# Scan layer of a four-layer image network on Trainium2: the first chunk's time steps made inside the convolution, the gate projected in the last chunk

### What is the reference?

```
xz = in_proj(groupnorm(x)); xin, z = split(xz)          # 256 + 256 channels
xc = silu(depthwise_conv3x3(xin) + conv_b)
for each of 4 directions k (row order, column order, and both reversed):
    dts, B, C = x_proj[k](xs[k]);  dt = softplus(dt_proj[k](dts) + bias[k])
    h = h * exp(dt * A) + (dt * u) * B                   # a scan over 4096 positions, 16 states
    y[k] = sum over states of h * C  +  D[k] * xs[k]
y = layernorm(sum over k of y[k], put back in place) * norm_g + norm_b
x = x + out_proj(y * silu(z))
```

### Which lines change?

The two matmuls that make the rows of chunk 0 are issued after the convolution's second chunk, and the two that make its time steps after the third. ScalarE makes the softplus of chunk 0 after its SiLUs of the third chunk, with one more switch of its function table to and from, and VectorE its part after the depthwise convolution of the fifth. The first four loads of B wait for the convolution's chunks that read the same part of XN, and the first drives wait for the depthwise convolution's end.

The gate z is projected from the image X instead of from its normalised copy: the weights are multiplied by the normalisation's scale (WZS), and the part of the mean is taken off as a bias. The 16 matmul pieces are issued one per state of the scan's last chunk, and ScalarE copies each out of its bank with the bias. After the scan ScalarE applies SiLU in eight operations of 1024 elements; the second normalisation of the image is gone.

The diff (the removed inner functions, which equal the new ones of the outer level, are cut):

```diff
@@ -98,7 +98,7 @@
 
         WK = sb("WK", P); WQV = sb("WQV", 2 * P); WO0 = sb("WO0", P)
         FW0 = sb("FW0", 4 * P); FW1 = sb("FW1", 4 * P)
-        WZ2 = sb("WZ2", 2 * P); WX1 = sb("WX1", P); TAP2 = sb("TAP2", 9 * P); TC2 = sb("TC2", 9); WO2 = sb("WO2", 2 * P)
+        WZ2 = sb("WZ2", 2 * P); WZS = sb("WZS", 2 * P); WX1 = sb("WX1", P); TAP2 = sb("TAP2", 9 * P); TC2 = sb("TC2", 9); WO2 = sb("WO2", 2 * P)
         XP2 = sb("XP2", KDIR * 2 * 40); DTW2 = sb("DTW2", KDIR * 2 * P)
         DTB2 = sb("DTB2", KDIR * 2); AN2 = sb("AN2", KDIR * 2 * SN)
         TAP3 = sb("TAP3", 9 * P); TAPU3 = sb("TAPU3", 3 * P)
@@ -386,6 +386,7 @@
         conv_done = sample_sem("conv_done"); conv_act = sample_sem("conv_act")
         px_frame = sample_sem("px_frame"); px_made = sample_sem("px_made"); px_copied = sample_sem("px_copied")
         dw_done = sample_sem("dw_done"); dw_act = sample_sem("dw_act")
+        z_scaled = sample_sem("z_scaled"); z_shift = sample_sem("z_shift"); z_copied = sample_sem("z_copied")
         z_proj = sample_sem("z_proj"); z_act = sample_sem("z_act")
         y_mean = sample_sem("y_mean"); y_cent = sample_sem("y_cent"); y_sq = sample_sem("y_sq")
         y_var = sample_sem("y_var"); y_rstd = sample_sem("y_rstd"); y_norm = sample_sem("y_norm")
@@ -437,6 +438,8 @@
                             e.wait_ge(S.rows_stored, 16 * (i // 8 + 1))
                         if i >= 4:
                             e.wait_ge(S.drive, 2 * (i - 4) + 2)
+                        else:
+                            e.wait_ge(conv_done, 2 * i + 2)
                         load(S.BW, S.b_loaded, i, 0)
                     if i >= 1:
                         if i >= 5:
@@ -559,6 +562,7 @@
                 sum_dt(0, 0)
                 sum_dt(0, 1)
                 make_du(0)
+                e.wait_ge(dw_act, NCH)
                 for u in range(3):
                     make_drive(u)
                 for u in range(S.units):
@@ -646,7 +650,7 @@
                     frame(3)
                     for j in range(NCH):
                         e.wait_ge(y_norm, j + 1)
-                        e.wait_ge(z_act, 2 * NCH)
+                        e.wait_ge(z_act, j + 1)
                         nc.gpsimd.tensor_tensor(Y2[:, :, ch(j)], Y2[:, :, ch(j)], Z2[:, :, ch(j)], MUL).then_inc(y_gated, 1)
                 if LAYERS > 3:
                     e.wait_ge(y_gated, NCH)
@@ -813,35 +817,42 @@
                     return r
                 tail(1, project)
 
+            def rows2(g, h):
+
+                if h == 0 and g:
+                    e.wait_ge(S2.dt_steps, 4 * g)
+                k = g // NCH
+                o = S2.like(bank(6), g)[0:40, 0]
+                mm(o, XP2[:, 40 * (2 * k + h):40 * (2 * k + h + 1)], S2.cols(BIG1, g)[:, h], h == 0, h == 1)\
+                    .then_inc(S2.rows_ready, 1)
+
+            def steps2(g, h):
+
+                e.wait_ge(S2.rows_copied, g + 1)
+                at = P * (2 * (g // NCH) + h)
+                mm(bank(7 - h), DTW2[32:32 + RANK, at:at + P], S2.R[32:32 + RANK, :]).then_inc(S2.dt_raw, 1)
+
             def scan2():
                 S = S2
 
...
-                for h in range(2):
-                    rows(0, h)
-                for h in range(2):
-                    steps(0, h)
+                def project_z(i):
+
+                    if i == 0:
+                        e.wait_ge(S.dt_steps, 4 * KDIR * NCH)
+                        e.wait_ge(z_scaled, 1)
+                    if i >= 2:
+                        e.wait_ge(z_copied, i - 1)
+                    mm(bank(6 + i % 2), WZS[:, ch(i % 2, P)], X[:, ch(i // 2)]).then_inc(z_proj, 1)
+
                 for u in range(S.units):
                     g, n = u // SN, u % SN
                     if g + 1 < KDIR * NCH:
                         if n < 2:
-                            rows(g + 1, n)
+                            rows2(g + 1, n)
                         if n in (3, 4):
-                            steps(g + 1, n - 3)
+                            steps2(g + 1, n - 3)
+                    else:
+                        project_z(n)
                     S.wait_weighed(e, u)
                     if n == 0 and g:
                         e.wait_ge(S.y_taken, g)
@@ -850,6 +861,9 @@
                     r.then_inc(S.summed, 1)
 
             def block2():
+                for h in range(2):
+                    r = mm(bank(7)[:, 2 + h:3 + h], WZ2[:, ch(h, P)], SM[:, 8:9])
+                r.then_inc(z_shift, 1)
                 e.wait_ge(frame_zero, 3)
                 for j in range(NCH):
                     if j >= 2:
@@ -863,18 +877,18 @@
                     for t in range(9):
                         r = mm(bank(j % 4), TAP2[:, ch(t, P)], xn_tap(j, t), t == 0, t == 8)
                     r.then_inc(conv_done, 1)
+                    if j == 1:
+                        e.wait_ge(conv_act, 1)
+                        e.wait_ge(dw_act, 1)
+                        for h in range(2):
+                            rows2(0, h)
+                    if j == 2:
+                        for h in range(2):
+                            steps2(0, h)
                 e.wait_ge(conv_act, NCH)
                 e.wait_ge(dw_act, NCH)
                 scan2()
                 e.wait_ge(S2.y_taken, KDIR * NCH)
-                for j in range(NCH):
-                    for h in range(2):
-                        c = 2 * j + h
-                        if c >= 2:
-                            e.wait_ge(z_act, c - 1)
-                        e.wait_ge(xn_again, 1 + j // 4)
-                        mm(bank(4 + h), WZ2[:, ch(h, P)], xn_mid(j)).then_inc(z_proj, 1)
-
                 def mean(j):
                     if j >= 2:
                         e.wait_ge(y_cent, j - 1)
@@ -1131,42 +1145,50 @@
                         rstd(j - 1)
                 rstd(NCH - 1)
 
+            def split2(g):
+
+                e.wait_ge(S2.rows_ready, 2 * g + 2)
+                if g:
+                    e.wait_ge(S2.dt_raw, 2 * g)
+                    e.wait_ge(S2.rows_stored, 16 * g)
+                act(S2.R[0:40, :], bank(6)[0:40, :], ACT.Copy).then_inc(S2.rows_copied, 1)
+
+            def softplus2(g, h, part):
+
+                at = 12 * g + 6 * h
+                raw = bank(7 - h)
+                bias = DTB2[:, 2 * (g // NCH) + h:2 * (g // NCH) + h + 1]
+                if part == 0:
+                    e.wait_ge(S2.dt_raw, 2 * g + h + 1)
+                    if 2 * g + h:
+                        e.wait_ge(S2.dt_steps, 2 * (2 * g + h))
+                    act(S2.TA, raw, ACT.Abs, bias=bias).then_inc(S2.softplus, 1)
+                    e.wait_ge(S2.softplus, at + 1)
+                    act(S2.E, S2.TA, ACT.Exp, scale=-1.0).then_inc(S2.softplus, 1)
+                elif part == 1:
+                    if g >= 2:
+                        e.wait_ge(S2.decay, 2 * SN * (g - 1))
+                        e.wait_ge(S2.du_ready, g - 1)
+                    act(S2.DT[g % 2][:, ch(h)], raw, ACT.Relu, bias=bias).then_inc(S2.softplus, 1)
+                    e.wait_ge(S2.softplus, at + 2)
+                    act(S2.MK, S2.E, ACT.Relu, bias=vec["edge"], scale=-1.0).then_inc(S2.softplus, 1)
+                else:
+                    e.wait_ge(S2.softplus, at + 3)
+                    act(raw, S2.E, ACT.Square, bias=vec["series"], scale=3 ** -0.5).then_inc(S2.softplus, 1)
+                    if g:
+                        e.wait_ge(S2.dt_made, 2 * g)
+                    act(S2.LE[:, ch(h)], S2.E, ACT.Ln, bias=vec["one"]).then_inc(S2.softplus, 1)
+
             def scan2():
                 S = S2
 
...
+                def copy_z(i):
+
+                    if i == 0:
+                        e.wait_ge(S.du_ready, KDIR * NCH)
+                    e.wait_ge(z_proj, i + 1)
+                    act(Z2[:, i % 2, ch(i // 2)], bank(6 + i % 2), ACT.Identity,
+                        bias=SM[:, 16 + i % 2:17 + i % 2]).then_inc(z_copied, 1)
 
                 def decays(u):
 
@@ -1198,10 +1220,6 @@
                         state = PS[:, lo:lo + 2, :]
                     act(HST2[:, 2 * n:2 * n + 2], state[:, :, last], ACT.Copy).then_inc(S.carried, 1)
 
-                split(0)
-                for h in range(2):
-                    for part in range(3):
-                        softplus(0, h, part)
                 decays(0)
                 for u in range(S.units):
                     g, n = u // SN, u % SN
@@ -1209,17 +1227,23 @@
                         decays(u + 1)
                     if g + 1 < KDIR * NCH:
                         if n == 2:
-                            split(g + 1)
+                            split2(g + 1)
                         if 4 <= n < 10:
-                            softplus(g + 1, (n - 4) // 3, (n - 4) % 3)
+                            softplus2(g + 1, (n - 4) // 3, (n - 4) % 3)
+                    elif n >= 3:
+                        copy_z(n - 3)
                     if S.of(u)[1] < NCH - 1:
                         carry(u)
```

(40 more changed lines are left out.)

### What did one profiled run look like?

The page is one execution under the profiler, slowest core; times in us unless marked ns, Lnnn a source line. Parts: engine busy times, 40 slices in busy tenths (PEclk is TensorE's granted clock), DMA queues, the critical chain, the costliest instruction groups (busy, mean ns, idle before and its releaser), DMA issues. The chain is left out here.

```text
span 40394.6 us, 270531 instructions
## 1 busy us (share of the span) xinstructions
PE 29251.1 (72%) x61476; PEld 11541.5 (29%) x61476; DVE 33936.9 (84%) x33869; ACT 19958.1 (49%) x37509; POOL 30996.0 (77%) x14776
## 2 busy tenths in 40 slices
PE   6777777777777777777777777777777777777777
PEld 3232232322323223232232322323223232232322
DVE  7969879698796987969879698796987969879698
ACT  4545545455454554545545455454554545545455
POOL 6949869498694986949869498694986949769497
PEclk8888888888888888888888888888888888888888
DMA  3424324243242432424324243242432424324243
GB/s 104 151 83 152 135 100 151 85 151 134 100 152 84 152 134 101 152 84 152 134 102 151 83 152 134 101 152 84 151 133 103 151 84 151 133 102 152 84 152 132
DMA packets 1387317, 5029.10 MB, mean 124 GB/s; under 512 B 164272, under 2 KB 165816, under 8 KB 1381440
## 3 DMA queue, kind: packets, MB, share of 16 engines
q1 hardware_dynamic: 1385536, 5010.20, 35.5%
HBM read 4938.25 MB, written 71.30 MB: 124 GB/s over the span
## 5 line engine op out<-in xcount | busy, mean ns | idle before, releaser
L662 PE MATMUL PS<-WORK,CST 128*128 128x512 f32 x36096 | 19792.8, 693 | 8395.9 <-POOL WORK L556 7606.2
L545 POOL TENSOR_TENSOR WORK<-WORK,XN 128x1024 f32<-128x1024 f32 x8192 | 19253.1, 2383 | 1.3
L662 PEld LDWEIGHTS PS<-WORK,CST 128*128 128x128 f32 x36096 | 7532.0, 220 | 20965.6 <-POOL WORK L556 10427.4
L1026 ACT ACTIVATE PS<-WORK,AN 128x512 f32<-128x512 f32 x17408 | 11307.0, 679 | 1984.9 <-DVE WORK L1576 1092.8
L1568 DVE TENSOR_TENSOR_SCAN PS<-PS,HST,WORK 128x512 f32<-128x512 f32 x8960 | 10975.2, 1272 | 45.4 <-ACT PS L1026 32.1
L1568 DVE TENSOR_TENSOR_SCAN WORK<-PS,HST,WORK 128x512 f32<-128x512 f32 x5376 | 6582.9, 1267 | 0.0
L556 POOL TENSOR_TENSOR WORK<-WORK,CWIDE 128x1024 f32<-128x1024 f32 x2048 | 4864.0, 2375 | 118.3 <-issue 65.2
L1026 ACT ACTIVATE HST<-PS 128x2 f32<-128x2 f32 x5152 | 858.6, 167 | 6586.2 <-DVE WORK L1576 6152.6
L632 POOL MEMSET XN<- 128x66 f32 x32 | 4.9, 154 | 5101.7 <-DVE SM L1414 5003.0
L1576 DVE TENSOR_TENSOR WORK<-PS,WORK 128x1024 f32<-128x1024 f32 x3072 | 3763.0, 1225 | 105.2
L1026 ACT ACTIVATE WORK<-PS 40x512 f32<-40x512 f32 (+2 forms) x1600 | 935.5, 598 | 3547.7 <-PE PS L662 2867.3
(11 more groups left out here) (158 smaller groups left out, 25260.5 us busy)
## 6 DMA issues: line engine op xcount, KB each, us to landing
XN<-xbc_rows SPq DMA_DIRECT2D x4096, 512.0 KB, 3.6
WORK<-xbc_rows SPq DMA_DIRECT2D x2816, 512.0 KB, 4.3
CWIDE<-xbc_rows SPq DMA_DIRECT2D x2304, 512.0 KB, 4.2
BIG<-in_spec_dram SPq DMA_DIRECT2D x32, 2048.0 KB, 12.3
X<-in_x_dram SPq DMA_DIRECT2D x68, 512.0 KB, 4.8
xbc_rows<-WORK SPq DMA_DIRECT2D x512, 64.0 KB, 3.1
out_dram<-X SPq DMA_DIRECT2D x64, 512.0 KB, 5.1
xbc_rows<-WORK SPq DMA_DIRECT2D x128, 32.0 KB, 1.6
```

The source lines that it names most:

```text
L545: nc.gpsimd.tensor_tensor(S.both(S.Q[u % 6]), S.both(S.DU[u // SN % 2]), S.wide(S.BW, u).unsqueeze(1).to_broadcast([P, 2, NT]), MUL).then_ ...
L662: return nc.tensor.matmul(o, w, r, start=start, stop=stop)
L1026: return nc.scalar.activation(o, i, f, **k)
```

### How long did it take before?

| | before |
|---|---|
| time, median of 3 (lowest to highest) | 40388.22 us (40377.25 to 40404.15) |
| time of the profiled execution | 40396.46 us |
| its span | 40394.6 us, mean granted TensorE clock 0.875 |
| VectorE busy | 33936.9 us, 84% |
| GpSimd busy | 30996.0 us, 77% |
| TensorE busy | 29251.1 us, 72% |
| ScalarE busy | 19958.1 us, 49% |
| DMA | mean 124 GB/s |

### What was expected?

It took layer 2 as a serial chain with TensorE bounding the convolution; 14.6 + 17 - 2.5 = 29.1 us an image, 466 us in all, gave 39922 us, range 39840 to 40040.

### Did it help?

The kernel now needs 1.2% less time.

The changed kernel takes 39924.92 us (median of 4, 39896.64 to 39939.99) against 40388.22 us (40377.25 to 40404.15): 463 us less, 29.0 us in each of the 16 images. The ratio is 0.9883, with a 95% interval of 0.9869 to 0.9897. The forecast was 39922 us. (A fourth run of the kernel before took 41463.38 us, 2.7% more than the others; as a slow run it stays out of these figures.) The profiled execution took 39896.64 us.

What follows compares the result with a forecast made beforehand.

Steps and rivals of the forecast that it cites:

- The start of the scan: Layer 2, between convolution and first scan: 6.8 us, including a longer convolution, in place of 21.4, a gain of 14.6 us.
- The head start of the drives: Drives are ahead by the scan's start, since VectorE ends its convolution before TensorE; nothing was added for that lead.
- The end of the scan: From the last added result to the first square, 23 us before: ScalarE's SiLUs start earlier, a gain of 17 us.
- The costs: Bias matmuls and their copy ahead of the projection, 1 us, plus TensorE's waits in the last chunk, 1.5 us.
- The last chunk's cost: In the scan's last chunk TensorE waits for ScalarE's copy, which can hold a ring buffer back: 1.5 us.
- The strongest way to slower: Last chunk: TensorE's sums lag the copies, 16 states each stall drives 3 us, giving 40690 us; chance of slower 0.01.

### Why was the prediction right?

The main cause of the 463 us: in each image two stretches in which the large engines stood idle behind a serial chain were emptied. The first time steps no longer stand between the convolution and the scan, and the 16 matmuls of the gate no longer between the scan and the means. From the convolution's end to the first scan it is now 2.8 us in place of 21.4, and from the last addition of a result to the first square of the output normalisation 9.3 us in place of 24.4. A kernel with the time steps alone changed took 40103.62 us, 264 less than the kernel before in the same round, and one with the gate alone changed 40214.42 us, 154 less.

**The start of the scan: forecast 14.6 us, measured 14.4.** The forecast read that TensorE ends the convolution last, priced eight more instructions at its pace of 0.43 us (3.5 us; measured 4.14) and counted what is left behind the convolution: a SiLU, a table load and the first decays (3.3 us; measured 2.8 from the convolution's end to the first scan). The wait fell from 21.4 to 2.8 us. It was safe to do this since VectorE's part of the convolution ended 13 us before TensorE's. The softplus put on ScalarE and VectorE in its middle took most of that slack: in the changed kernel the last depthwise SiLU starts at 12847.86, and TensorE ends at 12852.6.

The forecast priced a table load from the trace at 1.28 us, and the two more of them inside the convolution stood in ScalarE's idle time. The Trainium skill, page "ScalarE: Activation LUTs", section "What ACT_TABLE_LOAD costs", gives about 1283 ns for the load and about 1380 ns of drain on top, 2.66 us for a switch. The trace agrees with the first figure and shows nothing of the second: the SiLU started at 12852.65 takes 0.69 us, the load starts at 12853.36 and the decay at 12854.65, so the switch cost 1.3 us here.

**The head start of the drives: forecast nothing, measured 2.9 us.** The forecast saw that the drives would be ahead and added nothing. In the kernel before, GpSimd was busy for 53.60 of the first chunk's 53.60 us, so drives made before the scan starts are time saved in it. In the changed kernel the first drive starts 6.8 us before the first scan, and before 2.4. With the first drives held until the convolution's end, so that they again start 2.4 us before the scan, and all else as changed, the first two chunks took 3.6 us longer (111.2 against 107.6 us). This is the largest term that the sum lacked.

**The end of the scan: forecast 17 us, less 1.5 for the last chunk; measured 15.1, less 1.4.** The direction and the new limit were as forecast: ScalarE's chain of table load, eight SiLUs and table load, 10.3 us. It starts later than the forecast put it, 3.4 us before the last result is in (14643.4 against 14646.8) and not 5, because TensorE makes the last pieces of z between its last sums, and the last copy ends at 14643.4. The SiLUs were dearer in the forecast, 1.06 us each; eight in a row take 7.69 us, 0.96 each. The Trainium skill, page "ScalarE: Activation LUTs", section "What ACT_TABLE_LOAD costs", says that back-to-back ACTIVATEs overlap by about 93 ns; the trace agrees, with 0.10 us less in a row than for the one that stands alone. The start 1.7 us later, less the 0.7 us by which the chain is cheaper (10.3 against 11), makes 1.0 us of the 1.9. The other 0.9 us are the image that was read: there the stretch before took 25.3 us, with z's matmuls at a granted clock of 0.81, while the mean of the 16 images is 24.4 us, and eight of them took 23.6 or 23.7, at 0.90. The second normalisation on VectorE was no part of the gain: put back, it fell into idle time, and the stretch behind the last sum stayed 9.28 us.

**The costs: forecast 2.5 us, measured 3.4.** The four small matmul instructions for the gate's bias and what follows them cost 1.90 us and not 1. TensorE's granted clock rose from 0.5 to 1.0 (from 1.2 to 2.4 GHz) 10.1 to 11.4 us after the statistics in place of 7.5 to 8.1, so one or two more pieces of the projection ran at the lower clock: about 1.5 us. In images whose clock rose at the same moment, with and without them, they cost 0.4 us. Put behind the projection they cost 0.9 us on average in place of 1.9. The last chunk's cost was put down to stalls of the drives; there were none (the last chunk took 45.59 us before and 45.61 after), and the 1.44 us came behind it, since TensorE, with 24 instead of 16 instructions for four states, is a little behind when the last state is there.

**The strongest way to slower did not come.** It was that TensorE's sums wait for ScalarE's copies and hold the ring buffers back, 3 us a state. The waits are there, 0.3 to 0.8 us before seven of the 16 pieces. Timeline of the changed kernel's last chunk, TensorE and then GpSimd:

```profile
14626.81 1.12 PE L666 MATMUL PS<-X,WZS 128*128 128x512 f32 x2 [0.33 <-ACT BIG L1040]
14627.77 1.88 PE L666 MATMUL PS<-WORK,CST 128*128 128x512 f32 x4
14630.44 1.12 PE L666 MATMUL PS<-X,WZS 128*128 128x512 f32 x2 [0.79 <-ACT BIG L1040]
14631.40 1.88 PE L666 MATMUL PS<-WORK,CST 128*128 128x512 f32 x4
...
14624.40 6.97 POOL L548 TENSOR_TENSOR WORK<-WORK,XN 128x1024 f32<-128x1024 f32 x3
14631.33 2.34 POOL L559 TENSOR_TENSOR WORK<-WORK,CWIDE 128x1024 f32<-128x1024 f32 x1
```

GpSimd goes from drive to product with no wait; the ring of six buffers is deep enough for a sum that comes some 3 us later.

The sum of the terms was right to 0.1 us (29.1 forecast, 29.0 measured), and in part by luck: the missed head start of 2.9 us is balanced by 1.9 us too much at the scan's end, 0.2 too much at its start and 0.9 too little for the costs.

Without the head start, the first chunk's length follows TensorE's granted clock. TensorE's second group of sums there, eight matmuls, is what ScalarE and then VectorE wait behind. In the kernel before these took 3.7 us in 13 of the 16 images, at a granted clock of 1.00, and the first chunk 53.2 us; in the other three they took 6.3 us, at 0.58, and the chunk 55.4 us. With the drives held, and with the gate alone changed, no image had the clock at 1.00 there: 5.2 to 5.4 us at 0.68 to 0.71 went with a first chunk of 54.2 to 54.5 us, and 6.4 to 6.7 us at 0.55 to 0.57 with one of 55.4 to 55.8. With the head start the first chunk took 51.2 us in every image of every kernel that had it. So against the kernel before the head start is worth 2.0 us in the first chunk at full clock, and more where the clock is low. Why the clock differs there from kernel to kernel no run shows.

### What carries over to other kernels?

Read a serial stretch between two busy stages by its two ends: what engine sets the earlier end, and how much slack the others have before it; work that only needs the first pieces of that stage's result can go into the slack, at the price of the bound engine's own instructions. Then ask what else starts earlier: where the next stage is bound by the engine that prepares its inputs, a head start of a few buffers can be saved in it (here 4.4 us more of lead saved 2.9 us against the kernel before, and 3.6 against the changed kernel with the lead taken away). And when the work behind a stage is emptied, name the next chain there (here ScalarE's two table loads and SiLUs), since removing work that runs beside it and ends earlier, like the second normalisation here, brings nothing.

### What did the runs show of the hardware?

A few matmuls of one column ahead of the projection moved the rise of TensorE's granted clock by 2 to 4 us. Without them it rose 3.0 us after the projection's first matmul; with them the projection began 0.9 us later, and the clock rose 6 us after the first small matmul (from 12775.8 to near 12782). The Trainium skill, page "TensorE: Matmul & The Clock Gate", section "What's actually happening", says that the throttled state is the default and that activity releases it; the trace agrees, with 0.50 after a stretch in which TensorE was mostly idle, and 1.00 once the projection had run for a while. The small matmuls are not the only thing that can delay the rise: in the kernel with the time steps alone, which has none of them, one image of 16 rose only 10.1 us after the statistics, and in the one with the drives held, which has them, one rose after 8.3. What decides the instant, and why it differs from image to image, no run here shows.

VectorE slowed down beside GpSimd. In the changed kernel the sixth chunk of the depthwise convolution falls together with the first chunk's time steps on GpSimd. Timeline of VectorE and then of GpSimd:

```profile
12825.17 1.00 DVE L1634 TENSOR_SCALAR WORK<-WORK,TC 128x512 f32<-128x512 f32 x1 [0.64 <-ACT BIG L1040]
12826.20 7.45 DVE L1636 SCALAR_TENSOR_TENSOR WORK<-WORK,TC 128x512 f32<-128x512 f32 x7
...
12824.61 1.27 POOL L531 TENSOR_TENSOR WORK<-WORK 128x512 f32<-128x512 f32 x1 [4.08 <-DVE WORK L1562]
12825.96 2.42 POOL L538 TENSOR_TENSOR WORK<-WORK,BIG 128x1024 f32<-128x1024 f32 x1
```

VectorE's first operation took 1.00 us in place of 0.48 and the next seven 7.45 in place of 5.48, 2.5 us in all. The second loss is that of a single operation: the first of the seven, from 12826.20, took 2.72 us and ended 0.5 us after GpSimd's, and the other six took their usual 0.75. In all 16 images the seven operations of this chunk took 7.4 to 7.5 us, and those of the other chunks 5.48, though several of these have a SiLU on ScalarE beside them. These operations read and write SBUF alone. The scans, whose decay comes from PSUM, show nothing of it: two of them took 2.45 us from 14634.34, while GpSimd was idle, and 2.44 us from 14636.71, beside its last product. The slowdown cost nothing here, since the depthwise convolution had slack.
